# Fused cross-attention and mixture-of-experts kernel: new order of the first loads and of the five instruction streams

## What was changed

No operation is added or taken away; every list keeps its steps in another order. SyncE: the second context chunk is issued ahead of the values' first weights, the second chunk of the keys' weights ahead of the second half of batch 0 of x, and two later transfers change places. VectorE: the cleaning of chunk 1 is completed ahead of the first statistics and that of chunk 2 ahead of the statistics of tiles 2 and 3; the low parts of batch 0's tiles 2 and 3 come ahead of the statistics of batch 1, and the clip of the first scores and the low parts of batch 1 come ahead of the statistics of tile (2, 2). TensorE, ScalarE, GpSimd and BANKS have many steps moved by one or a few places.

```diff
@@ BANKS @@
-    "K2 Q02 Q03 Q10 S12 S15 W02 Q23 W10 S25 Q32 S32 S36 W23 U10 W32 U12 E32",
-    "K3 S00 S04 Q11 S13 S16 W03 S20 W11 S26 Q33 S33 S37 E21 U30",
-    "h00 h02 S01 S05 Q12 Q13 S17 Q20 S21 W12 S27 U00 W20 U01 U11 W33 U13 U20 U22",
+    "K2 S00 S04 Q11 S12 S15 W02 Q23 W10 S25 Q32 S32 S36 W23 U10 W32 U12 E32",
+    "K3 S01 S05 Q12 S13 S16 W03 S20 W11 S26 Q33 S33 S37 E21 U30",
+    "h00 h02 Q02 Q03 Q10 Q13 S17 Q20 S21 W12 S27 U00 W20 U01 U11 W33 U13 U20 U22",
...
@@ SyncE @@
             ctx_load(0)
             wk_load(0)
+            ctx_load(1)
             wv_load(0)
-            ctx_load(1)
             x0_load(0)
             wv_load(1)
             ctx_load(2)
+            wk_load(1)
             x0_load(1)
-            wk_load(1)
             wk_load(2)
...
@@ TensorE @@
             hs_transpose(0, 0)
+            values(2)
             hs_transpose(0, 1)
             keys(2)
             hs_transpose(0, 2)
             hs_transpose(0, 3)
-            values(2)
...
+            scores(0, 1)
             expert_means()
-            scores(0, 1)
             query(1, 0)
...
+            query(2, 0)
+            sums(1, 1)
             weigh(1, 1)
-            sums(1, 1)
-            query(2, 0)
...
             hid_transpose(0, 0)
+            down(0, 2)
...
@@ ScalarE @@
             wq_high(2)
+            hs_hi(0, 2)
             wq_high(3)
-            hs_hi(0, 2)
             hs_hi(0, 3)
...
@@ VectorE @@
             clean_marks(1)
             clean_limited(1)
+            clean_finite(1)
             tile_stats(0, 0)
-            clean_finite(1)
             tile_stats(0, 1)
             clean_marks(2)
+            clean_limited(2)
+            clean_finite(2)
             tile_stats(0, 2)
             tile_stats(0, 3)
-            clean_limited(2)
-            clean_finite(2)
...
-            tile_stats(1, 0)
             hs_lo(0, 2)
             hs_lo(0, 3)
+            tile_stats(1, 0)
...
             hs_lo(1, 0)
+            clip(0, 0)
             hs_lo(1, 1)
-            clip(0, 0)
-            tile_stats(2, 2)
             hs_lo(1, 2)
             hs_lo(1, 3)
-            tile_stats(2, 3)
+            tile_stats(2, 2)
             clip(0, 1)
             clip(0, 2)
             clip(0, 3)
+            tile_stats(2, 3)
+            centre_experts()
             reciprocals(0, 0)
+            reciprocals(0, 1)
             hs_turn(2, 0)
-            centre_experts()
-            reciprocals(0, 1)
...
```

More of the change, by code:

```diff
@@ L439, in _ @@
             spread_out(1, 1)
+            x1_fetch(0, 0)
             spread_in(1, 1)
-            x1_fetch(0, 0)
             x1_send(0, 1)
@@ L461, in _ @@
             store(0, 1)
+            x1_send(2, 1)
             store(0, 2)
-            x1_send(2, 1)
             store(0, 3)
@@ L685, in _ @@
             hs_transpose(1, 0)
+            query(0, 3)
             hs_transpose(1, 1)
-            query(0, 3)
             hs_transpose(1, 2)
             hs_transpose(1, 3)
+            scores(0, 1)
             expert_means()
-            scores(0, 1)
             query(1, 0)
@@ L732, in _ @@
             up(0, 0)
-            down(0, 2)
             down(0, 3)
@@ L736, in _ @@
             scores(3, 1)
+            down(1, 1)
             sums(3, 0)
-            down(1, 1)
             project(2, 0)
@@ L743, in _ @@
             project(2, 2)
+            project(2, 3)
             hid_transpose(0, 1)
-            project(2, 3)
             up(0, 1)
+            hid_transpose(1, 0)
             weigh(3, 1)
-            hid_transpose(1, 0)
             up(0, 2)
@@ L767, in _ @@
             x1_transpose(3, 2)
+            x1_transpose(3, 3)
             down(3, 0)
@@ L772, in _ @@
             hid_transpose(2, 1)
-            x1_transpose(3, 3)
             down(3, 2)
@@ L937, in _ @@
             hs_hi(0, 0)
+            hs_norm(0, 2)
             hs_hi(0, 1)
-            hs_norm(0, 2)
             hs_norm(0, 3)
@@ L953, in _ @@
             up_high()
+            query_out(0, 1)
             wo_high(1)
             hs_norm(1, 0)
-            query_out(0, 1)
-            wo_high(2)
             hs_norm(1, 1)
@@ L960, in _ @@
             query_out(0, 2)
+            exp_scores(0, 0)
             hs_norm(1, 3)
             hs_hi(1, 0)
-            hs_hi(1, 1)
-            exp_scores(0, 0)
             exp_scores(0, 1)
             query_out(0, 3)
+            hs_hi(1, 1)
             hs_hi(1, 2)
             hs_hi(1, 3)
+            wo_high(2)
             exp_scores(0, 2)
@@ L995, in _ @@
             hs_hi(2, 1)
+            x1_squares(0, 0)
             hs_hi(2, 2)
             hs_hi(2, 3)
-            x1_squares(0, 0)
             projected_squares(0, 2)
@@ L1007, in _ @@
             query_out(2, 0)
+            att_hi(1, 1)
             hs_norm(3, 3)
-            att_hi(1, 1)
             x1_squares(0, 3)
             query_out(2, 1)
+            x1_out(0, 0)
+            query_out(2, 2)
+            x1_out(0, 1)
             att_hi(1, 2)
-            query_out(2, 2)
-            x1_out(0, 0)
-            x1_out(0, 1)
+            query_out(2, 3)
             att_hi(1, 3)
-            query_out(2, 3)
+            exp_scores(2, 0)
             seed(1, 0)
-            exp_scores(2, 0)
             seed(1, 1)
@@ L1022, in _ @@
             exp_scores(2, 1)
+            x1_out(0, 2)
             seed(1, 3)
-            x1_out(0, 2)
+            x1_out(0, 3)
             projected_squares(1, 0)
-            x1_out(0, 3)
             down_scaled(0, 0)
@@ L1030, in _ @@
             exp_logits(0, 0)
-            projected_squares(1, 1)
             x1_squares(1, 0)
             hs_hi(3, 0)
+            projected_squares(1, 1)
             hs_hi(3, 1)
             hs_hi(3, 2)
+            hs_hi(3, 3)
             projected_squares(1, 2)
-            hs_hi(3, 3)
-            x1_squares(1, 1)
             projected_squares(1, 3)
             hid_hi(0, 0)
+            x1_squares(1, 1)
+            down_scaled(0, 2)
             exp_scores(2, 2)
@@ L1045, in _ @@
             x1_squares(1, 3)
+            query_out(3, 1)
             x1_out(1, 0)
-            query_out(3, 1)
             x1_out(1, 1)
@@ L1050, in _ @@
             query_out(3, 3)
+            x1_out(1, 2)
             att_hi(2, 0)
@@ L1053, in _ @@
             exp_scores(3, 0)
+            exp_scores(3, 1)
             att_hi(2, 2)
-            exp_scores(3, 1)
-            x1_out(1, 2)
             x1_out(1, 3)
             att_hi(2, 3)
-            down_scaled(0, 2)
             down_scaled(0, 3)
+            exp_scores(3, 2)
             seed(2, 0)
-            exp_scores(3, 2)
+            exp_scores(3, 3)
             hidden_tanh(0, 1)
+            exp_logits(0, 1)
+            down_scaled(1, 0)
             seed(2, 1)
             seed(2, 2)
-            exp_logits(0, 1)
-            down_scaled(1, 0)
-            exp_scores(3, 3)
+            down_scaled(1, 1)
+            hidden_tanh(1, 0)
+            projected_squares(2, 0)
             seed(2, 3)
-            down_scaled(1, 1)
-            projected_squares(2, 0)
-            hidden_tanh(1, 0)
             exp_logits(1, 0)
+            x1_squares(2, 0)
             projected_squares(2, 1)
-            x1_squares(2, 0)
+            x1_squares(2, 1)
             experts_seed(2, 1)
             projected_squares(2, 2)
-            x1_squares(2, 1)
             hid_hi(0, 1)
+            att_hi(3, 0)
             projected_squares(2, 3)
-            att_hi(3, 0)
             att_hi(3, 1)
@@ L1093, in _ @@
             seed(3, 2)
+            exp_logits(1, 1)
             seed(3, 3)
-            exp_logits(1, 1)
             down_scaled(2, 0)
             down_scaled(2, 1)
+            x1_squares(2, 3)
             hidden_tanh(1, 1)
             hidden_tanh(2, 0)
-            x1_squares(2, 3)
             projected_squares(3, 0)
@@ L1106, in _ @@
             experts_seed(2, 3)
+            projected_squares(3, 2)
             x1_squares(3, 0)
-            projected_squares(3, 2)
+            experts_seed(3, 1)
             x1_squares(3, 1)
-            experts_seed(3, 1)
             hid_hi(1, 1)
@@ L1118, in _ @@
             x1_out(3, 1)
+            hidden_tanh(2, 1)
             exp_logits(2, 1)
-            hidden_tanh(2, 1)
             x1_out(3, 2)
@@ L1124, in _ @@
             down_scaled(3, 1)
+            x1_out(3, 3)
+            exp_logits(3, 0)
             hidden_tanh(3, 0)
-            exp_logits(3, 0)
             hid_hi(2, 1)
-            x1_out(3, 3)
+            experts_seed(3, 2)
             down_scaled(3, 2)
-            experts_seed(3, 2)
             down_scaled(3, 3)
@@ L1383, in _ @@
             wq_low(1)
+            wq_low(2)
             mask_limits()
-            wq_low(2)
             wq_low(3)
-            tile_stats(1, 0)
             hs_lo(0, 2)
             hs_lo(0, 3)
+            tile_stats(1, 0)
             tile_stats(1, 1)
@@ L1394, in _ @@
             centre_wo(1)
+            value_blocks(0)
             centre_wo(2)
```

(48 more changed lines are left out.)

## The computation

```python
B, S, T, H, NH, HD, E, K, I = 4, 512, 64, 512, 16, 32, 8, 2, 16
# x: (4,512,512) f32, ctx: (4,64,512) f32, mask: (4,64)
hs = layernorm(x); at = nan_clean(ctx)
q = proj(hs, Wq, bq); k = proj(at, Wk, bk); v = proj(at, Wv, bv)      # 16 heads of 32
scores = clip(q @ k.T / sqrt(HD), -50, 50); scores = where(attend, scores, -50)
probs = softmax(scores)
delta = clip(residual_scale, 0, 0.3) * ((probs @ v) @ Wo.T + bo)
x = x + layernorm(delta) * ln_gamma + ln_beta
y = layernorm(x)
gate = softmax(y @ router_w.T), kept for the top 2 of 8 experts
x = x + sum_e gate[e] * (silu(y @ down_w[e].T) @ up_w[e].T)
```

## The kernel as it stood

| | |
|---|---|
| time, median of 2 runs | 180.99 us (180.61 to 181.38) |
| the profiled execution's own time | 181.04 us |
| its span | 179.3 us |
| PE (TensorE matmul) busy | 170.5 us, 95% |
| PEld (weight load) busy | 125.5 us, 70% |
| DVE (VectorE) busy | 132.1 us, 74% |
| ACT (ScalarE) busy | 117.0 us, 65% |
| POOL (GpSimd) busy | 103.1 us, 57% |
| granted TensorE clock | 9 tenths or more in all 40 slices of the span |
| the chain that ended last, by engine | PE 54%, DVE 20%, DMA 9%, SPq 6%, issue 4%, POOL 3%, ACT 2% |

### One profiled run, no edit

The page is one execution under the profiler, slowest core; times in us unless marked ns, Lnnn a source line. Parts: engine busy times, 40 slices in busy tenths (PEclk is TensorE's granted clock), DMA queues, the critical chain, the costliest instruction groups (busy, mean ns, idle before and its releaser), DMA issues.

```text
span 179.3 us, 3552 instructions
## 1 busy us (share of the span) xinstructions
PE 170.5 (95%) x1208; PEld 125.5 (70%) x1208; DVE 132.1 (74%) x302; ACT 117.0 (65%) x239; POOL 103.1 (57%) x157
## 2 busy tenths in 40 slices
PE   7989999979999999999999999999999999989990
PEld 7557686748735687687788678477767798878870
DVE  3498999996997587696159782277898978567971
ACT  3029719975557756687998564299636695788650
POOL 6042199975947429899987981093334864375000
PEclk9999999999999999999999999999999999999999
DMA  5899994000359953159880274801407567000347
GB/s 168 276 394 365 388 354 171 2 0 4 101 144 342 294 106 117 77 181 339 271 205 3 120 216 168 229 6 62 131 19 233 172 242 231 2 2 2 117 178 294
DMA packets 18050, 30.14 MB, mean 168 GB/s; under 512 B 3056, under 2 KB 8176, under 8 KB 17776
## 3 DMA queue, kind: packets, MB, share of 16 engines
q1 hardware_dynamic: 18032, 29.92, 51.3%
HBM read 19.95 MB, written 9.96 MB: 167 GB/s over the span
## 4 chain that ended last, share of the span: by engine, by line
PE 54%; DVE 20%; DMA 9%; SPq 6%; issue 4%; POOL 3%; ACT 2%; DVEq 0%; ACTq 0%
PE ps L486 44%; DMA xs<-x 5%; PE ps L600 3%; DVE ln_st L1296 2%; PE ps L586 2%; PE ps L614 2%; DMA x_turned<-x_scratch 2%; DVE xs L1308 2%; PE ps L504 2%; DVE v_sb L1197 2%; DMA x_scratch<-x_turned 2%; POOL attt_lo L1570 1%; DVE xs L1239 1%; DVE hs_lo L1152 1%; DVE stage L1212 1%
## 5 line engine op out<-in xcount | busy, mean ns | idle before, releaser
L1570 POOL TENSOR_TENSOR attt_lo<-wk,attt_hi 128x512 fp32r<-128x512 f32 x16 | 21.4, 1359 | 11.8 <-ACT attt_hi L846 11.8
L486 PE MATMUL ps<-wo_hi,attt_hi 128*128 128x512 f32 x64 | 25.8, 403 | 0.3 <-POOL attt_lo L1570 0.3
L486 PE MATMUL ps<-wo_hi,attt_lo 128*128 128x512 f32 x64 | 25.3, 395 | 0.0
L486 PE MATMUL ps<-wo_lo,attt_hi 128*128 128x512 f32 x64 | 25.2, 394 | 0.0
L1566 POOL TENSOR_TENSOR xs<-xs,beta_bc 128x512 f32<-128x512 f32 x16 | 20.6, 1326 | 7.9 <-DMA beta_bc<-beta 6.8
L1212 DVE TENSOR_SCALAR stage<-stage,exp_max 128x1024 f32<-128x1024 f32 x16 | 13.1, 831 | 8.5 <-ACT stage L828 8.5
L809 ACT ACTIVATE hs<-xs,ln_bias,ln_rstd 128x512 f32<-128x512 f32 x16 | 12.1, 807 | 10.6 <-POOL ln_bias L1558 10.6
L815 ACT ACTIVATE q_sb<-ps,bq_sb 128x512 f32<-128x512 f32 x16 | 10.9, 683 | 11.9 <-PE ps L486 7.8
L828 ACT ACTIVATE stage<-ps 128x1024 f32<-128x1024 f32 x16 | 16.0, 1024 | 3.4 <-PE ps L586 3.4
L486 PE MATMUL ps<-hst_hi,wq_hi 128*128 128x512 f32 x44 | 17.8, 404 | 0.0
L486 PE MATMUL ps<-dr_raw,x1t 128*128 128x136 f32 x128 | 16.8, 283 | 0.8 <-DVE hidt_lo L1152 0.8
(11 more groups left out here) (127 smaller groups left out, 402.0 us busy)
## 6 DMA issues: line engine op xcount, KB each, us to landing
wk<-rz_scratch SPq DMA_DIRECT2D x32, 128.0 KB, 2.7
out<-xs SPq DMA_DIRECT2D x16, 256.0 KB, 2.6
xs<-x SPq DMA_DIRECT2D x3, 1024.0 KB, 8.0
x_scratch<-x_turned SPq DMA_DIRECT2D x6, 512.0 KB, 3.0
x_turned<-x_scratch SPq DMA_DIRECT2D x24, 128.0 KB, 3.0
hs_scratch<-hs_turned SPq DMA_DIRECT2D x2, 1024.0 KB, 4.9
hs<-hs_scratch SPq DMA_DIRECT2D x8, 256.0 KB, 5.5
wk<-wk_t SPq DMA_DIRECT2D x4, 256.0 KB, 6.9
```

Of the source, the lines that this page charges most:

```text
L486: last = pe.matmul(dst, w, m, start=start and i == 0, stop=stop and i == n - 1, skip_group_check=unseen)
L1570: pool.tensor_tensor(attt_lo[:, :, c, :], att[:, c, :].rearrange("p (t n) -> p t n", t=NT), attt_hi[:, :, c, :].bitcast(F32), ALU.subtract ...
```

## Measured

The changed kernel takes 185.91 us (median, 183.95 to 187.14) against 181.17 us for the kernel before. The profiled execution took 185.91 us and has a span of 183.9 us, 4.6 us more than before.

What follows compares the result with a forecast made beforehand. TensorE was taken to bound the kernel, 170.5 of 179.3 us busy; a lead of some 0.8 us carried to the end, less 0.1 us for new small waits, gave 181.0 - 0.7 = 180.3 us, range 178.9 to 181.5 us.

Steps and rivals of the forecast that it cites:

- The step that failed: Behind 60 us: TensorE runs nearly without a gap, so the lead of some 0.8 us is carried to the end.
- The rival: Follow-up theory, no chance given: batch 1's moved second half of sums and reciprocals starts the delay at 75 us.
- First wait: TensorE's 1.0 us wait for the cleaned second context chunk: loaded earlier and cleaned first, about 0.6 us is won.
- Second wait: TensorE's 1.2 us wait for the low part of batch 1's transposes: that comes 0.9 to 1.1 us earlier.
- Third wait: TensorE's 0.8 us wait for the low part of the hidden units, late in the kernel: neither smaller nor larger.
- The other side: Before the projection or in the last 20 us: moved steps and changed banks open 1.5 us of waits, giving 181.8 us.

## Looking back

### Why the prediction was wrong

**What was forecast.** 180.3 us, 0.7 us less than before, since TensorE is busy 95% of the time and the change can only shorten its waits. Measured: 185.91 us against 181.17 us.

**The step that failed** is "behind 60 us TensorE runs nearly without a gap, so the lead is carried to the end", with 0.1 us set aside for new small waits. TensorE ran without a gap because the steps of the other four engines and of the transfer queue came just in time, not because they had room. The moves behind 60 us were read as small; three of them sit on one chain.

**The main cause** is three moved steps around the residual of tile (1,1) in batch 1. Its squares were moved behind a ScalarE step that waits for a transfer, its power on GpSimd behind two low parts of 1.3 us each, and its transposition on VectorE behind another tile's scaling of 0.6 us. The changed kernel shows ScalarE and GpSimd so:

```profile
96.53 0.62 ACT L839 CAST hst_hi<-hs 128x512 fp32r<-128x512 f32 x1 [0.85 <-DMA hs<-hs_scratch]
97.06 0.59 ACT L909 ACTIVATE cen<-ps 128x512 f32<-128x512 f32 x1
```

```profile
97.23 2.55 POOL L1576 TENSOR_TENSOR hst_lo<-hs,hst_hi 128x512 fp32r<-128x512 f32 x2 [2.96 <-ACT hst_hi L839]
99.76 0.27 POOL L1585 TENSOR_SCALAR d_ve<-d_sq,rs_sq 128x1 f32<-128x1 f32 x1
```

The squares run at 97.06 us (before 93.95 us) and the power ends at 100.7 us (before 95.8 us). The send of a half of batch 1's x1 to DRAM, which needs the transposition, is issued at 103.71 instead of 99.95 us and lands after 4.95 instead of 2.65 us. The transfer queue issues in order, so the reciprocals of batch 2 behind the send's fetch slip from 113.29 to 118.41 us, TensorE stands still for 3.2 us at 121 us, and its clock then runs at half in most executions, which takes 1.7 us more.

With the three steps put back the kernel took 182.57 us (ratio to the kernel before 1.0037), with the transposition alone put back 182.70 us (1.0069), and with the three moves alone in the kernel before 185.03 us (1.0256), there by a 1.8 us wait for a bank and again 1.7 us of half clock. So the moves are shown to be the cause, and in the changed kernel one of them is enough: the transposition behind the scaling. By which wait they reach TensorE depends on the orders around them.

**How 1 us became 3.** The three moves do not make the send 3.8 us late. With them put back it was still issued at 102.59 us, 2.6 us later than before, since other moved steps held it (the scaling of the next tile began at 99.57 us, before at 97.60 us), and that lateness did no measurable harm. The three moves add 1.1 us of issue and 2.1 us of landing (4.95 against 2.85 us). The longer landing is nothing that the lists show, but it repeats: in all three kernels with a long send a 16 KB packet of loaded instructions got in among the packets of the send, 1.00 to 1.15 us after its issue, in none of the five with a short one. One microsecond more of lateness met it.

**The rival fell.** The second half of batch 1's sums and reciprocals was moved too, and TensorE waited 0.9 us for it at 88.8 us. With that path put back on TensorE, VectorE and in the transfer queue that wait went, but the time was 186.11 us and the long wait 3.3 us. With the early part of the change alone in the kernel before the time was 181.16 us, so the early part is not the cause either.

**First wait, mis-sized.** I forecast 0.6 us from cleaning the second context chunk earlier. The wait for the cleaned chunk did go, but the values' first weights, now issued behind that chunk, came later:

```profile
4.96 2.27 PE L560 MATMUL ps<-compare,wk 128*128 128x256 f32 x8
7.52 3.95 PE L570 MATMUL ps<-xs,compare 128*128 128x512 f32 x8 [0.28 <-DMA xs<-wv_t]
11.31 1.89 PE L560 MATMUL ps<-compare,wk 128*128 128x256 f32 x8
13.52 0.63 PE L504 MATMUL ps<-ident,hs 128*128 128x128 f32 x4 [0.32 <-ACT hs L809]
```

The values began at 7.52 us instead of 6.86 us, and a wait of 0.32 us for the first normalised tile came in. The values' second weights, which I took to land near 9.1 us, released their weight load at 9.48 us. The first query started at 21.78 us against 21.85 us: 0.07 us won. Swapping two loads in a full queue moved the wait to the other operand. The wait itself was in part chance: in the kernel before with the three moves alone, whose loads stand in the old order, the same values ran from 6.85 us with no wait in between.

**Second wait, moved rather than won.** I forecast 0.9 to 1.1 us from low parts that come ahead of the statistics. The 1.2 us wait of batch 1's first query for a low part is gone in all kernels with the new early order. But in the six profiled executions of them TensorE waited 0.24, 0.25, 0.79, 0.81, 1.23 and 1.27 us for a low part one step earlier, at a transposition at 36 to 38 us. The changed kernel's own execution had the shortest of these waits, and its first projection started at 59.60 us against 60.40 us. That 0.8 us is the forecast lead, but by luck of that execution: the other five started at 59.75 to 60.70 us. The part of the change up to 60 us alone took 181.16 us against 181.54 us (ratio 0.9968, 0.9919 to 1.0017), too small to be told from nothing.

**Third wait.** I left the 0.8 us wait for the low part of the hidden units as it was. It is not among the waits of the changed kernel.

**The other side**, new waits opened by the many moved steps, was named in the prediction, but for the stretch before the projection or the last 20 us, with 1.5 us and 181.8 us. The wait came at 121 us, in between. The price left out that the clock can fall behind such a wait and that in-order streams hand one late step on to all that stand behind it. In the range of 178.9 to 181.5 us a single broken chain had no place.

**Queues.** By the Trainium skill (Perfetto Trace Analysis, Tensor Engine Instruction), "ACT/DVE/GPSIMD are strict FIFO". The trace agrees: ScalarE of the changed kernel waited 3.7 us for the fetch of x1, up to 120.81 us, while the next step's input had been ready since 118.8 us.

### What to carry to other kernels

An engine that is busy 95% of the time doesn't make the others' order harmless: for each moved step ask what it now stands behind, and whether that waits for a transfer or a slower engine. Follow the moved steps up to the next transfer in an in-order queue, and list what is queued behind it. In a kernel bound by TensorE, price a new wait of two or three microseconds with the clock's fall behind it; here that added 1.7 us to 1.8 and 3.2 us in the profiled executions. Don't read a win from the start time of one profiled execution: at 60 us kernels with the same order up to there differed by 1.1 us.

### What the runs showed of the hardware

The granted clock fell to one half behind waits of TensorE of 3.2 us (changed kernel), 3.3 us (sums path put back), 3.7 us (spread ahead of fetch) and also 1.8 us (three moves alone, where sums and scores on 32 rows or columns ran just ahead of the wait). It did not fall behind waits of 0.5 to 1.3 us. The half clock took 1.7 us in three of these four traces and about 3 us in the one with the 3.7 us wait, where it was 0.50 from 128 to 134 us. It is not the same in every execution: three of twelve of the changed kernel and one of four with the three moves alone show a mean granted clock of 0.997 or more. By the Trainium skill (TensorE: Matmul & The Clock Gate, Part 1: The HAM clock gate) the gate has two states, 4/8 and 8/8. The trace agrees, with 0.50 in the window between the two changes of the clock and 1.00 before and after.

The same 512 KB send of x1 (1,0) landed 4.95, 4.99 and 4.90 us after its issue in the changed kernel, the one with the sums path put back and the one with the spread moved ahead, and within 2.9 us in the other five. The traces keep the packets of the transfers, and they show what lengthened it. The send is 128 packets of 4 KB. In the five short cases all of them are through 2.4 us after the issue. In the three long ones 120 are, and the last eight, one sixteenth of them on a core with 16 DMA engines, run one after another from 2.8 to 4.5 us. Ahead of them stands a 16 KB packet of queue 8, of the kind `instruction`: it starts 1.15, 1.00 and 1.04 us after the issue, in the midst of the send, takes 1.69, 1.88 and 1.75 us, and the first of the eight starts as it ends. In the other five kernels no instruction packet starts in the first 2.3 us; in the two changed kernels with steps put back it comes 2.38 and 2.39 us after the issue, when the send is through.

Transfers by queue and kind (packets, MB, share of the 16 engines' time) of the changed kernel, first from the issue to 105.9 us, then from 106.3 to 108.4 us in 40 slices, where the last packets of the send are seen one by one; last, from the issue to the landing, the kernel before with the three moves alone, without an instruction packet:

```profile
q1 hardware_dynamic: 168, 0.51, 57.6%
q8 instruction: 1, 0.02, 4.8%
```

```profile
DMA  0000500000003000010010010010010010000000
q1 hardware_dynamic: 18, 0.04, 5.7%
```

```profile
q1 hardware_dynamic: 288, 0.59, 57.5%
```

That a load of instructions held up one of the engines is read from these traces, eight of eight; no run moved the load alone, and what sets its time is not shown. The distance to the small store of the reciprocals, the other suspect, is not the reason: it was 0.84 to 0.85 us in the three long cases and 1.44 us in the two with steps put back, but with the three moves alone it was 0.85 us as well and the send took 2.61 us.
